# Four mixtures that take centred tokens and the reciprocal root as a later factor

**Profile.** How to read it: one execution, slowest core, us unless ns; L and a number is a source line. 1 busy time by engine, 2 the same in 40 slices (tenths; PEclk the granted TensorE clock), 3 DMA queues, 4 the chain that set the end, 5 groups by cost and what they waited for, 6 DMA issues and landing times.

```text
span 170.6 us, 3651 instructions; the slowest of 8 cores (170.1 to 170.6 us)
## 1 busy us (share of the span) xinstructions
PE 164.5 (96%) x1356; PEld 148.3 (87%) x1356; DVE 88.7 (52%) x344; ACT 71.2 (42%) x278; POOL 2.7 (2%) x12
## 2 busy tenths in 40 slices
PE   7999999999999999999999999999999999999993
PEld 5689799997679889889999999999788699999992
DVE  3167745569456867757465555557766720110010
ACT  3034149363234524127555647688111244434330
POOL 5000000000000000000000000000000000000000
PEclk9999999999999999999999999999999999999999
DMA  5999999999999999920799999998700000000000
GB/s 149 219 319 324 318 339 326 338 337 329 342 341 335 335 336 347 306 95 0 214 282 282 320 344 291 307 283 283 261 6 4 2 0 0 4 0 2 0 4 12
DMA packets 6286, 35.56 MB, mean 208 GB/s; under 512 B 694, under 2 KB 1276, under 8 KB 5244
## 3 DMA queue, kind: packets, MB, share of 16 engines
q1 hardware_dynamic: 6264, 35.32, 64.3%
q10 hardware_dynamic: 4, 0.00, 0.0%
HBM read 35.26 MB, written 0.05 MB: 207 GB/s over the span
## 4 chain that ended last, share of the span: by engine, by line
PE 82%; DVE 10%; DMA 3%; issue 2%; ACT 1%; SPq 0%; DVEq 0%
PE ps L620 23%; PE ps L658 23%; PE ps L662 14%; PE ps L383 3%; PE ps L378 3%; DMA shared<-patches_dram 3%; PE ps L578 2%; PE ps L451 2%; PE ps L474 2%; PE ps L494 2%; DVE st L936 2%; PE ps L425 1%; DVE xhat L930 1%; DVE h L1232 1%; PE ps L544 1%
## 5 line engine op out<-in xcount | busy, mean ns | idle before, releaser
L658 PEld LDWEIGHTS ps<-xm,ring 128*128 128x128 f32 x392 | 56.1, 191 | 2.2
L658 PE MATMUL ps<-xm,ring 128*128 128x68 f32 x392 | 55.8, 262 | 0.0
L620 PE MATMUL ps<-ring,actT 128*68 128x192 f32 x244 | 53.5, 327 | 0.0
L383 PE MATMUL ps<-filler 128*128 128x256 bf16 x207 | 28.9, 283 | 1.8 <-POOL filler L885 1.1
L620 PEld LDWEIGHTS ps<-ring,actT 128*68 128x68 f32 x244 | 28.0, 141 | 2.0 <-DVE actT L1209 0.2
L662 PE MATMUL ps<-xlow,ring 128*128 128x136 f32 x196 | 29.1, 287 | 0.0
L383 PEld LDWEIGHTS ps<-filler 128*128 128x128 bf16 x207 | 20.3, 102 | 6.7 <-DVE mv L937 2.2
L662 PEld LDWEIGHTS ps<-xlow,ring 128*128 128x128 f32 x196 | 25.1, 190 | 0.1
L813 ACT ACTIVATE gate<-ps,bias_of 128x68 f32<-128x68 f32 x65 | 15.9, 315 | 18.5 <-PE ps L658 18.4
L1232 DVE SCALAR_TENSOR_TENSOR h<-ps,cw,h 68x192 f32<-68x192 f32 x21 | 8.6, 411 | 24.6 <-PE ps L620 24.6
L840 ACT ACTIVATE actT<-ps,bias_of 128x68 f32<-128x68 f32 x48 | 10.8, 324 | 14.7 <-PE ps L658 14.6
(11 more groups left out here) (205 smaller groups left out, 162.3 us busy)
## 6 DMA issues: line engine op xcount, KB each, us to landing
ring<-W_dram SPq DMA_DIRECT2D x24, 864.0 KB, 24.5
ring<-W_dram SPq DMA_DIRECT2D x8, 1152.0 KB, 8.2
p_l<-p_l_dram SPq DMA_DIRECT2D x1, 955.0 KB, 9.2
p_l<-p_l_dram SPq DMA_DIRECT2D x1, 905.0 KB, 27.3
p_l<-p_l_dram SPq DMA_DIRECT2D x1, 595.0 KB, 6.7
ring<-W_dram SPq DMA_DIRECT2D x1, 576.0 KB, 19.4
shared<-patches_dram SPq DMA_DIRECT2D x1, 390.0 KB, 3.6
p_m<-p_m_dram SPq DMA_DIRECT2D x1, 368.0 KB, 7.8
```

The source lines that it names most:

```text
L383: pe.matmul(ps[:, bank, 0:256], filler[:, 0:128], filler[:, :], start=True, stop=True)
L620: last = pe.matmul(y_of(L, e), actT[:, U % ACT_BUFS, k * T:(k + 1) * T], wd[k], start=(b == 0), stop=(b == m["down"] - 1))
L658: last = pe.matmul(hid[:, i * T:(i + 1) * T], wu[i], xm[:, :], start=(at == 0), stop=(at == n_up - 1))
```

**Starting point.**

- time, median of 3 runs: 173.19 us
- profiled execution, its own time: 172.4 us
- its span, slowest core: 170.6 us (all cores 170.1 to 170.6)
- granted TensorE clock: 1.0 on every core
- busy TensorE, VectorE, ScalarE: 164.5, 88.7, 71.2 us
- share of the chain that ended last: TensorE 82%, VectorE 10%, DMA 3%, ScalarE 1%

**Task.**

```python
h = h + attn0(layernorm(h));  h = h + moe0(layernorm(h))      # n = 0, 1
h = h + attn1(layernorm(h));  h = h + moe1(layernorm(h))      # n = 2, 3
h = h + attn2(layernorm(h));  h = h + moe2(layernorm(h))      # n = 4, 5
h = h + attn3(layernorm(h));  h = h + moe3(layernorm(h))      # n = 6, 7
# a mixture, x = layernorm(h):
logits = x @ gate_w + gate_b              # moe3: relu(x @ Wr1 + br1) @ Wr2 + br2
w      = top-k weights of the logits
y      = sum_e w[:, e] * (act(x @ Wu[e] + bu, x @ Wg[e] + bg) @ Wd[e] + bd)
# moe2 puts an rmsnorm with a scale on x, and adds x itself to y
```

**Modification.** For the four mixtures (n = 1, 3, 5, 7) the tokens are turned centred, without the reciprocal root: `xc` and `xclow` hold them, and unit 0 and the gate project them. VectorE puts the root on a diagonal; TensorE multiplies a matrix of ones by it, which gives a tile `rstd_row` with the root of each token in every partition. With it VectorE scales the tokens (`xm`, `xlow`) for all units but the first, and the hidden values of unit 0 in PSUM, into `hid0`. The gate's logits are multiplied by the root in a VectorE step or in the scale of the exponential, and in the fourth mixture the router is moved to unit 1. In the second and fourth mixture the stream's last sum also gives the sum of each row (`accum_out`), and VectorE centres from that sum ahead of its statistics. Part of the diff:

```diff
-BUSY_SUMS, BUSY_NORM = (5, 7, 18, 10, 18, 7, 9, 12), (9, 9, 9, 9, 9, 11, 9, 9)
+BUSY_SUMS, BUSY_NORM = (5, 7, 18, 10, 18, 7, 9, 12), (9, 2, 9, 2, 9, 2, 9, 2)
...
+RSTD_BANK, RSTD_AT, GATE_AT = 3, (3, 7, 3, 7), (5, 6, 5, 5)
+SUMMED = (3, 7)
...
             def transpose_x(n, twice=False):
 
                 keep_busy(BUSY_SUMS[n], G_BANK)
-                pe.wait_ge(mean_ready, n + 1)
-                keep_busy(BUSY_NORM[n], G_BANK)
-                x = xrms if n == 5 else xhat
+                if n not in SUMMED:
+                    pe.wait_ge(mean_ready, n + 1)
+                    keep_busy(BUSY_NORM[n], G_BANK)
                 for part in range(2):
-                    pe.wait_ge(ln_ready, 2 * n + part + 1)
                     if n % 2:
-                        last = flip(ps[:, X_BANKS[part], 0:T], x[0:T, part * K0:(part + 1) * K0])
+                        if part:
+                            pe.wait_ge(centred_ready, n + 1)
+                        else:
+                            pe.wait_ge(wide_centred, n // 2 + 1)
+                        last = flip(ps[:, X_BANKS[part], 0:T], centred[0:T, part * K0:(part + 1) * K0])
                     else:
+                        pe.wait_ge(ln_ready, n + part + 1)
                         for bank in XT_BANKS[part][:2 if twice else 1]:
                             last = flip(ps[0:KC, bank, 0:T], xhat[0:T, part * KC:(part + 1) * KC])
                     last.then_inc(xT_psum, 1)
...
-                    if L != 1:
-
-                        pe.matmul(ps[0:T, G_BANK, 0:E], ident[:, 0:T], V[f"gwb{L}"], start=True, stop=False)
-                    pe.matmul(ps[0:T, G_BANK, 0:E], xm[:, :], gw[:, 0, :], start=(L == 1), stop=False)
-                    pe.matmul(ps[0:T, G_BANK, 0:E], xlow[:, 0, :], gw[:, 1, :], start=False,
+                    pe.matmul(ps[0:T, G_BANK, 0:E], xc[:, :], gw[:, 0, :], start=True, stop=False)
+                    pe.matmul(ps[0:T, G_BANK, 0:E], xclow[:, 0, :], gw[:, 1, :], start=False,
                               stop=True).then_inc(gate_psum, 1)
...
+                    if u == 1:
+                        pe.wait_ge(xn_ready, L + 1)
+                        if L == 3:
+                            router_hidden()
+                    wide_x, low_x = (xm, xlow) if u else (xc, xclow)
...
-                        if u == j == 0:
+                        if u == 0 and at == RSTD_AT[L]:
+                            pe.wait_ge(diag_ready, L + 1)
+                            pe.matmul(ps[:, RSTD_BANK, 0:T], ones[:, :], rstd_diag[:, :], start=True,
+                                      stop=True).then_inc(rstd_psum, 1)
+                        if u == 0 and at == GATE_AT[L]:
                             pe.wait_ge(x1_ready, X1_TAKEN.index(n) + 1)
-                            if L == 3:
-                                router_hidden()
-                            else:
+                            if L < 3:
                                 gate_logits()
                         if j < 0:
-                            last = pe.matmul(hid[:, i * T:(i + 1) * T], wu[i], xm[:, :], start=(at == 0),
+                            last = pe.matmul(hid[:, i * T:(i + 1) * T], wu[i], wide_x[:, :], start=(at == 0),
                                              stop=(at == n_up - 1))
                         else:
 
-                            last = pe.matmul(pairs[:, :, j, :], wl[j], xlow[:, :, :], start=(at == 0),
+                            last = pe.matmul(pairs[:, :, j, :], wl[j], low_x[:, :, :], start=(at == 0),
...
-                    if L == 3 and u == 0:
+                    if L == 3 and u == 1:
                         gate_logits()
...
             def centre(n):
 
+                if n in SUMMED:
+                    return
                 sc_.wait_ge(mean_ready, n + 1)
-                last = act_(centred[0:T, 0:D], stream(n), ACT.Identity, bias=mv[0:T, 0:1], scale=-1.0)
                 if n % 2:
-                    last = act_(centred[0:T, D:256], stream(n)[:, K0:D], ACT.Identity, bias=mv[0:T, 0:1], scale=-1.0)
-                last.then_inc(centred_ready, 1)
+                    if STREAM_BANK[n] is not None:
+                        sc_.wait_ge(wide_centred, n // 2 + 1)
+                    act_(centred[0:T, K0:256].rearrange("p (a b) -> p a b", a=2),
+                         stream(n)[:, K0:D].unsqueeze(1).broadcast_to([T, 2, K1]), ACT.Identity,
+                         bias=mv[0:T, 0:1], scale=-1.0).then_inc(centred_ready, 1)
+                else:
+                    act_(centred[0:T, 0:D], stream(n), ACT.Identity, bias=mv[0:T, 0:1],
+                         scale=-1.0).then_inc(centred_ready, 1)
                 if n in SAVED_BY_ACT:
                     act_(h[0:T, :], stream(n), ACT.Copy).then_inc(h_saved, 1)
-                if n == 5:
-                    sc_.wait_ge(factors_of_rstd, n + 1)
-                    act_(rstd5[0:T, :], nt[0:T, 6:7], ACT.Copy, scale=nt[0:T, 12:13]).then_inc(rstd_ready, 1)
 
             def take_x(n):
                 if n % 2:
                     sc_.wait_ge(xT_psum, 2 * n + 1)
                     scale = V["nscale"][:, 0:1] if n == 5 else 1.0
-                    act_(xm[:, :], ps[:, X_BANKS[0], 0:T], ACT.Copy, scale=scale).then_inc(x_ready, 1)
+                    act_(xc[:, :], ps[:, X_BANKS[0], 0:T], ACT.Copy, scale=scale).then_inc(x_ready, 1)
+                    if n == 5:
+                        sc_.wait_ge(factors_of_rstd, n + 1)
+                        act_(rstd5[0:T, :], nt[0:T, 6:7], ACT.Copy, scale=nt[0:T, 12:13]).then_inc(rstd_ready, 1)
+                    sc_.wait_ge(rstd_psum, n // 2 + 1)
+                    act_(rstd_row[:, :], ps[:, RSTD_BANK, 0:T], ACT.Copy).then_inc(rstd_row_ready, 1)
...
+                        sc_.wait_ge(rstd_taken, L + 1)
                         sc_.wait_ge(gate_psum, L + 1)
-                        act_(sc[0:T, 0:E], ps[0:T, G_BANK, 0:E], ACT.Exp, scale=-1.0).then_inc(gate_out, 1)
+                        act_(sc[0:T, 0:E], ps[0:T, G_BANK, 0:E], ACT.Exp, scale=rstd[0:T, :]).then_inc(gate_out, 1)
...
+                def hidden_there(u, half):
+
+                    if u:
+                        sc_.wait_ge(h_psum, u0 + u + 1)
+                    else:
+                        sc_.wait_ge(h_scaled, 2 * L + half + 1)
...
                     functions(u)
+                    if L == 3 and u == 0:
+                        router_relu()
+                        gate_exp()
...
             def layernorm(n):
                 x_in = stream(n)
                 w = 1 + (n == 5)
+                if n in SUMMED:
+                    total = hsum[0:T, :]
+                    stt(out=centred[0:T, 0:K0], in0=total.broadcast_to([T, K0]), scalar=1.0 / D, in1=x_in[:, 0:K0],
+                        op0=ALU.mult, op1=ALU.subtract).then_inc(wide_centred, 1)
+                    stt(out=centred[0:T, K0:256].rearrange("p (a b) -> p a b", a=2),
+                        in0=total.unsqueeze(2).broadcast_to([T, 2, K1]), scalar=1.0 / D,
+                        in1=x_in[:, K0:D].unsqueeze(1).broadcast_to([T, 2, K1]),
+                        op0=ALU.mult, op1=ALU.subtract).then_inc(centred_ready, 1)
                 link(dve.bn_stats(st[0:T, 0:6], x_in))
                 dve.bn_aggr(mv[0:T, :], st[0:T, 0:9 if w == 1 else 6]).then_inc(mean_ready, 1)
                 dve.wait_ge(mean_ready, n + 1)
+                if n % 2 and n not in SUMMED:
+                    ts(centred[0:T, 0:K0], x_in[:, 0:K0], mv[0:T, 0:1], -1.0, ALU.subtract,
+                       ALU.mult).then_inc(wide_centred, 1)
                 x = mv[0:T, 1:2]
                 if w == 2:
 
@@ -945,14 +1010,22 @@
                     link(ts(x[:, 0:1], mv[0:T, 1:2], EPS, None, ALU.add))
                 rsqrt(x, w)
                 dve.wait_ge(factors_of_rstd, n + 1)
+                if n % 2 == 0:
+                    dve.wait_ge(centred_ready, n + 1)
+                    normalise(xhat, D)
+                    return
+                factors = nt[0:T, 5 + w:6 + w], nt[0:T, 11 + w:12 + w]
+                ts(rstd_diag[0:T, :], ident[0:T, 0:T], *factors, ALU.mult, ALU.mult).then_inc(diag_ready, 1)
+                if n < 7:
+                    stt(out=rstd[0:T, :], in0=factors[0], scalar=-1.0 if n == 3 else 1.0, in1=factors[1], op0=ALU.mult,
+                        op1=ALU.mult).then_inc(rstd_taken, 1)
+
+            def add_normalised(n):
+
                 dve.wait_ge(centred_ready, n + 1)
-                if w == 1:
-                    normalise(xhat, 0, 256 if n % 2 else D)
-                    return
-                normalise(xrms, 1, 256)
-
+                dve.wait_ge(wide_centred, n // 2 + 1)
                 dve.wait_ge(rstd_ready, 1)
-                stt(out=h[0:T, :], in0=centred[0:T, 0:D], scalar=rstd5[0:T, :], in1=x_in,
+                stt(out=h[0:T, :], in0=centred[0:T, 0:D], scalar=rstd5[0:T, :], in1=stream(n),
                     op0=ALU.mult, op1=ALU.add).then_inc(h_saved, 1)
...
```

(112 more changed lines are left out.)

**After the run.** The kernel now needs 0.8% less time.

The changed kernel takes 171.58 us (median of 5 runs, 171.53 us at its lowest), the kernel before 173.12 us in the same comparison. The ratio is 0.992, 95% interval 0.990 to 0.994: faster by 1.0 to 1.7 us, within the 2% that was forecast, and 0.02 us from the predicted 171.6 us. One run of each kernel was in the slow state (198.2 and 199.79 us); the ratio leaves it out, and the medians of the other four are 171.57 and 173.04 us.

The account below looks back on a forecast made before the run. The prediction took TensorE to bound the kernel inside the mixtures, waiting at their heads for VectorE's normalisation. Savings of 0.65 + 0.2 + 0.25 + 0.5 = 1.6 us take 173.19 to 171.6 us, range 169.8 to 173.0.

Parts of the forecast that it names:

- the 2% that was forecast: Whole kernel: change in time stays within 2%, chance 0.85; faster by over 2% 0.11, slower by over 2% 0.04.
- The ceiling: Heads of the four mixtures: transposes move up 0.9, 1.4 (third) and 1.5 us (second, fourth), at most 5.3 us saved.
- The first mixture, 0.65 us: First mixture: the transpose moves up by 0.9 us, of which about 0.65 us lasts.
- The second, 0.2 us, by waiting for the root's row: Second mixture: unit 1 waits for the root's row via TensorE, ScalarE and VectorE, leaving 0.2 us of 1.5.
- The third, 0.25 us, because its first activations have no slack: Third mixture: first activations come only 0.25 us forward, so TensorE starts early and waits at the down matmul.
- The fourth, 0.5 us, of 1.5 us with 1.0 taken back: Fourth mixture, statistics to unit 2: transpose gains 1.5 us; waits for tokens' second part and root take 1.0 back.
- The slower kernel of 177 us: VectorE's queue delays first activations 0.7 us in three mixtures, fourth's router stalls unit 2 by 2 us: about 177 us.
- The sum: Savings of the four mixtures together: 0.65 + 0.2 + 0.25 + 0.5 = 1.6 us.
- my prediction had 0.2: VectorE's added work in the mixtures: putting the root on the diagonal takes 0.2 us.

**Why the prediction was right, and the terms that were not.**

The main cause of the result: the change moves the tokens' transposes forward by 5.24 us in the four mixtures, and only 1.34 us of that reach the end (by the trace; about 1.5 us by the medians, 173.12 and 171.58 us), because TensorE then waits for steps that the change left late or added (3.0 us), and has one matmul more in each mixture (0.9 us). In the second and fourth mixture TensorE waits for the second part of the tokens and for the root's row. Taking the matmul that sends the root's row ahead of the first of these waits, an edit of two numbers, brought 1.7 us more (169.84 us), 0.82 and 0.73 us of it seen in these two stages. In the third it waits for unit 0's activations, which stand behind the scaling of unit 0's hidden values on VectorE: without it the stage was 0.57 us shorter. For the first mixture no edit was tried; its account goes by the rows alone.

- **The ceiling.** I said that the transposes move by 0.9, 1.5, 1.4 and 1.5 us, 5.3 us in all. They moved by 0.88, 1.53, 1.29 and 1.54 us, 5.24 in all. The third's first transpose was 0.1 us later than said.
- **The first mixture, 0.65 us.** Measured 0.53 us. Its first up matmul came 0.68 us earlier; the row's matmul adds 0.22 us to TensorE there, and the gate's bias matmul, which goes, gives back about 0.1 us.
- **The second, 0.2 us, by waiting for the root's row.** Measured 0.29 us. The size is about right, the reason is half of it. The wait is there (0.62 us from start to start, ahead of unit 1), but it is the second of two: 0.44 us go earlier, in the wait for the tokens' second part, which I had named for the fourth alone, and 0.22 us in the row's matmul, which I had named nowhere.
- **The third, 0.25 us, because its first activations have no slack.** Measured 0.28 us, and the activations end 0.28 us earlier after the statistics than before. TensorE starts 1.09 us earlier and waits 0.70 us for them. With the scaling of the hidden values left out the stage was 0.57 us shorter; with the top-k weights put behind the activations 0.17 us, though the chain of waits runs through them.
- **The fourth, 0.5 us, of 1.5 us with 1.0 taken back.** This is the step that missed most: the two waits were sized too small and the matmul was left out. Measured 0.24 us. From start to start the wait for the tokens' second part is 0.60 us, that for the root's way over TensorE, ScalarE and VectorE 0.61, together 1.2 where I had 1.0, and the row's matmul itself takes 0.23. About 0.1 us came back from the router's move to unit 1: before, TensorE stood about that long for its ReLU (0.83 us after the start of six narrow loads, where 0.69 is usual), and now the ReLU ends at 138.89 us, ahead of TensorE's use of it at 139.23.
- **The slower kernel of 177 us.** It asked for first activations 0.7 us later than before in three mixtures and for a stall of 2 us by the fourth's router. The activations came 0.20 and 0.28 us earlier in the first and third mixture; in the second they came 0.36 us later, and TensorE did not wait for them. The router stalled nothing.
- **The sum.** I had 1.6 us in all; the trace has 0.53 + 0.29 + 0.28 + 0.24 = 1.34 us. That the medians say about 1.5 us, and so nearly 1.6, is partly luck: their interval is 1.0 to 1.7 us.

The accumulated sum, for which the second and fourth mixture were treated apart, brings next to nothing as shipped: without it the kernel took 171.73 us (ratio to the kernel before 0.993, against 0.992), though the transposes came 0.6 us later in each: TensorE's wait for the tokens' second part had hidden the earlier transpose. With the row's matmul early it is worth 0.51 and 0.28 us in the two stages (169.84 us with it, 170.90 without; the medians are 0.3 us further apart than the stages). The two parts hide each other: a faster start pays only once the wait behind it is gone.

**What to carry to other kernels.**

When an input of TensorE is brought forward, write down every other value that the same unit of work needs, with the place at which it stands in its engine's queue; the latest sets the start, and a value that goes over three engines should be sent as soon as its source is there, in a gap that TensorE has anyway. Test a part of a change beside the fix of the wait behind it too: alone the accumulated sum was worth 0.2 us, with that wait gone 0.8 us. And a chain of waits that runs through some steps doesn't say that the end moves by their length: here 1.2 us of top-k steps were moved off it and 0.17 us came.

**What the runs showed of the hardware.**

- The accumulated output of a VectorE sum is a row of its own, `DVE_READ_ACCUMULATOR`, of 0.08 us, which starts 0.34 us after a sum listed with 0.41 us. The Trainium skill (VectorE: DVE Perf Modes, "Two Vector instructions with no wait between them") says that such an operation is two instructions, and the trace agrees.
- The root on a diagonal of 68x68 takes VectorE 0.31 us; my prediction had 0.2. In the second mixture 1.2 us pass from the row's matmul (49.22 us) to unit 1's first load (50.41). The matmul, ScalarE's copy and VectorE's two products cover 1.0 us of them, and the three handovers from engine to engine add 0.04, 0.03 and 0.12 us.
- On ScalarE the next instruction starts 0.09 us ahead of the listed end of a group of three (76.78 against 76.87 us), so a branch read by listed ends is put that much too late. TensorE's weight loads do the same: six are listed with 0.77 us, and the next six start 0.69 us after them.
- ScalarE's three bias steps of 128x68 are listed with 0.84 us where they read the scaled values from SBUF, and with 0.73 us where they read them from PSUM in the kernel without the scaling.
